# Decoder kernel on one core: convolution stage with lanes counted round, product rows kept in PSUM, and set-up work moved to other stages and queues

## The chip, the cores and the metric

The kernel runs on one core of a Trainium2 chip. The metric is the device time of one execution in microseconds, the median over several runs. The engines are TensorE (PE, with its weight loads shown apart as PEld), VectorE (DVE), ScalarE (ACT), GpSimd (POOL) and SyncE (SP), which here only issues DMAs. Names such as L1088 are lines of the kernel before.

## The reference, cut to what matters

The program is a decoder of six residual layers, each followed by a layer norm, over x of 8 batches x 256 tokens x 512 (float32): causal attention (here "mha"), a long convolution ("conv"), a mixture of experts ("moe"), grouped attention ("gqa"), cross attention ("cross") and a block-quantised feed-forward ("mx"). The change is in the second layer and in what surrounds it:

```python
def _L0_xattn_ref(k, v, q, ssm_kernel, D, head_dim):   # k = v = ctx_2048, q = x, head_dim = 8
    B, HD, L = k.shape                                  # 8, 256, 512
    H = HD // head_dim                                  # 32 heads of 8 lanes
    kv = jnp.einsum('bhil,bhjl->bijhl', k_, v_)         # 8 x 8 products of lanes
    kv_f = jnp.fft.rfft(kv, n=2 * L)
    kernel_f = jnp.fft.rfft(ssm_kernel, n=2 * L)
    y = jnp.fft.irfft(kv_f * kernel_f, n=2 * L)[..., :L]
    out = y + kv * D[None, None, None, :, None]
    out = jnp.einsum('bijhl,bhil->bjhl', out, q_)       # sum over i
x = _layernorm(x + _L0_xattn_ref(ctx_2048, ctx_2048, x, ...))
```

For each head the products of lanes i and j are convolved along the 512 positions with the head's taps, a gain times the product is added, and the result is weighted with lane i of q and summed over i. As k and v are the same tensor, product (i, j) is product (j, i), so 36 of 64 are enough.

## The kernel before, in words

The layers run one after another, each in its own stage with a barrier behind it. `attention` (L132) runs 8 batches as rounds. SP's part of a round loads x two batches ahead (L339), loads the residual rows (L370) and stores the batch before (L373), in this order in one queue. PE, DVE, ACT and POOL work through units of two heads.

`convolution` (L868) has three blocks. Block a (L893 to L931): SP loads x, PE transposes each of 16 tiles of 128 tokens, and DVE copies the 128x512 result into `qT` in one instruction (L931). Block b (L934 to L1110) is a loop over 32 heads, two buffers of everything, u = h % 2. For a head h:

- SP loads the Toeplitz strip of the taps (128 x 512, L977) and the keys (L979), and stores zeros into one part of `sorted_x` or `sorted_y` (L982, L984), which the moe stage needs zeroed.
- DVE adds the gain to the strip's diagonal (`add_gain`, L1070). ACT rounds the strip to its high half (L1036) and POOL subtracts to get the low half (L1013).
- POOL multiplies the lanes (`multiply`, L1005): 8 instructions, the a-th with lanes a to 7 against lane a, 36 products x 8 batches x 4 chunks of positions = 1152 elements a partition. ACT rounds them (L1038, 128x1152); DVE subtracts three of the four chunks for the low half (`split`, L1076, 128x864), POOL the fourth (`split_last_chunk`, L1019, 128x288).
- PE convolves (L1049 to L1054, by `mm3` at L92 to L94): 10 pairs of chunks x 3 products of halves = 30 matmuls of 288 columns into four PSUM banks `y_ps[:, u]`.
- DVE applies q (`apply`, L1079): 15 multiplies of PSUM by q into `terms` (L1088 with lane i of q against pairs i to 7; L1091 the mirrored ones, written with a step of 8 elements), then one `tensor_reduce` of 128x2048 elements over i, read with a step of 8 (L1096).

What orders the engines: POOL's loop is multiply(h), split_strip(h), split_last_chunk(h). ACT waits for y_full (PE done with head h-2) before it overwrites the strip. PE waits for all three low halves and for `y_freed`. DVE's loop is split(h+1), add_gain(h+2), apply(h). Block c (L1113 on) transposes back, adds x and normalises; it is the same in both kernels.

Of the kernel before, what the change touches and what calls it, by code (L numbers as in the profile page):

```python
# [131 lines left out]
def attention(nc, c, tag, kind, x_in, x_out, w):  # L132
# [7 lines left out]
    with ExitStack() as ctx:  # L140
# [76 lines left out]
        spare = sem("spare")  # L217

# [118 lines left out]
        def _(sp):  # L337
# [6 lines left out]
            def run(r):  # L344
# [518 lines left out]
PAIRS = CW * (CW + 1) // 2  # L863
PAIR0 = [sum(CW - j for j in range(i)) for i in range(CW)]
# [3 lines left out]
def convolution(nc, c, tag, x_in, x_out, kernels, gains, keys, sorted_x, sorted_y):  # L868

    with ExitStack() as outer:
# [3 lines left out]
        qT = sb("qT", [P, LC, B, CH, CW], F32)  # L887
# [4 lines left out]

        with ExitStack() as ctx:  # L893
            room = Room(nc, ctx, tag + "a")
            t_ps = room.ps("t_ps", [P, 2, LC, P], F32)
            x_batches = x_in.rearrange("(b t p) d -> b p t d", p=P, t=NT)
            x_loaded = [room.sem(f"x_loaded{u}") for u in range(2)]
            turned, copied = room.sem("turned"), room.sem("copied")
            block = ctx.enter_context(nc.Block())

            @block.sync
            def _(sp):
                for u in range(2):
# [20 lines left out]
            def _(dve):  # L924
                dve.sem_inc(copied, 2)
                with dve.Fori(0, N // 2) as i:
                    for u in range(2):
                        n = i * 2 + u
                        dve.wait_ge(turned, n + 1)
                        dst = qT[:, :, :, :, :].rearrange("p k b h i -> p k (b h i)")[:, :, bass.ds(n * P, P)]  # L930
                        nc.vector.tensor_scalar(dst, t_ps[:, u, :, :], 1.0, None, ALU.mult).then_inc(copied, 1)  # L931


        with ExitStack() as ctx:  # L934
            room = Room(nc, ctx, tag + "b")
            sb, sem = room.sb, room.sem
            gain = sb("gain", [P, CH], F32)
            diag = sb("diag", [P, P], F32)
            strip = sb("strip", [P, 2, D], F32)
            strip_hl = (sb("strip_hi", [P, 2, D], F32R), sb("strip_lo", [P, 2, D], F32R))  # L940
            k_sb = sb("k_sb", [P, 2, LC, B, CW], F32)
            kk = sb("kk", [P, 2, LC, B, PAIRS], F32)
            kk_hl = (sb("kk_hi", [P, 2, LC, B, PAIRS], F32R), sb("kk_lo", [P, 2, LC, B, PAIRS], F32R))
            terms = sb("terms", [P, LC, B, CW, CW], F32)
            zeros = sb("zeros", [P, 4, D], F32)
            zeros_ready, zeroed = sem("zeros_ready"), sem("zeroed")


            zero_x = sorted_x.rearrange("(m p q) d -> m p q d", p=P, q=4)
            zero_y = sorted_y[2 * TOKENS:2 * TOKENS + CH // 2 * P, :].rearrange("(m p) d -> m p d", p=P)  # L950
            assert zero_x.shape[0] == CH // 2 and 2 * TOKENS + CH // 2 * P >= UNITS * ROWS
            y_ps = room.ps("y_ps", [P, 2, LC, 512], F32)
            gain_in, diag_ready = sem("gain_in"), sem("diag_ready")
            strip_in = [sem(f"strip_in{u}") for u in range(2)]
            k_in = [sem(f"k_in{u}") for u in range(2)]
            gained, multiplied = sem("gained"), sem("multiplied")
            strip_hi, hi = sem("strip_hi"), sem("hi")
            lo, strip_lo, last_lo = sem("lo"), sem("strip_lo"), sem("last_lo")
            y_full, y_freed = sem("y_full"), sem("y_freed")
            own = sem("own")  # L960
            reduced = sem("reduced")
            block = ctx.enter_context(nc.Block())

            def all_heads(eng, step):
                with eng.Fori(0, CH // 2) as i:
                    for u in range(2):
                        step(i, u)

            @block.sync
            def _(sp):  # L970
                sp.dma_start(gain[:, :], row_of(gains, CH)).then_inc(gain_in, 16)

                def step(i, u):
                    h = i * 2 + u
                    sp.wait_ge(strip_lo, h + 1)
                    src = bass.AP(kernels.tensor, kernels.offset, [[PAD + D, CH], [1, P], [1, D]])
                    sp.dma_start(strip[:, u, :], src[bass.ds(h, 1)].rearrange("o p c -> (o p) c")).then_inc(strip_in[u], 16)  # L977
                    sp.wait_ge(multiplied, h + 1)
                    sp.dma_start(k_sb[:, u].rearrange("p k b i -> p (k b i)"),  # L979
                                 keys[bass.ds(h, 1)].rearrange("o p k b i -> (o p) (k b i)")).then_inc(k_in[u], 16)  # L980
                    if u == 0:
                        sp.dma_start(zero_x[bass.ds(i, 1)].rearrange("o p q d -> (o p) q d"), zeros[:, :, :]).then_inc(zeroed, 16)  # L982
                    else:
                        sp.dma_start(zero_y[bass.ds(i, 1)].rearrange("o p d -> (o p) d"), zeros[:, 0, :]).then_inc(zeroed, 16)  # L984
                sp.wait_ge(zeros_ready, 1)
                all_heads(sp, step)
                sp.wait_ge(zeroed, CH * 16)
# [1638 lines left out]
```

## Time and profile before

| | us |
|---|---|
| runs, median of 3 (lowest, highest) | 2838.16 (2826.15, 2844.03) |
| the profiled execution | 2833.39 |
| its span in the trace | 2831.4 |
| busy PE / DVE / POOL / ACT over the span | 2202.8 / 1858.6 / 1179.5 / 728.9 |
| granted TensorE clock, mean over the span | 0.876 |

Times are read within the span, which starts at 0. A granted clock of 1.0 is 2.4 GHz, 0.5 is 1.2 GHz. In a row of the timeline the first number is the start, the second the duration; a record of DVE reaches a little beyond the start of the next one.

### The profile page before, as it was taken

To read this page: it belongs to the slowest core of one execution; us is meant where nothing else is said; L and a number is where in the kernel's file an instruction comes from. 1 tells how busy PE (TensorE), PEld (TensorE's weight loads), DVE (VectorE), ACT (ScalarE), POOL (GpSimd) and SP (SyncE) were. 2 spreads that over 40 slices of the span, in tenths; PEclk is the share of its full clock that TensorE was granted. 3 is DMA by queue.
4 is the path that set the end of the run, shared out by engine and by line. 5 is a ranking of instruction groups with operands and counts; after the bars stand their busy time and mean duration, and the time that the engine had idled before them with its cause. 6 is when DMAs were issued, how large, how long until landed. Compare 5 with 4: busy or idle time off the path is not lost. (4 is left out here: it accounts for less than half of the span.)

```text
span 2831.4 us, 47252 instructions
## 1 busy us (share of the span) xinstructions
PE 2202.8 (78%) x14922; PEld 1767.0 (62%) x14923; DVE 1858.6 (66%) x3955; ACT 728.9 (26%) x2213; POOL 1179.5 (42%) x1803
## 2 busy tenths in 40 slices
PE   7999965666468999997998705888868989867776
PEld 6777744565368898986888703656547777643332
DVE  4666656999829767763444355777746666647897
ACT  3333311111113111112212102333323333322332
POOL 2433325555205555553444063555514444412333
PEclk9999977888559999998999857978769999989998
DMA  2001014333135333324342262110031111031111
GB/s 97 31 30 37 23 62 146 119 119 119 48 112 190 109 96 122 105 90 157 134 136 93 96 197 88 31 45 30 23 122 36 46 44 36 24 112 41 44 56 38
DMA packets 115886, 232.37 MB, mean 82 GB/s; under 512 B 12624, under 2 KB 33744, under 8 KB 113744
## 3 DMA queue, kind: packets, MB, share of 16 engines
q1 hardware_dynamic: 105936, 191.34, 20.6%
q0 software_dynamic: 9856, 39.85, 4.4%
q8 instruction: 49, 0.80, 0.1%
q14 instruction: 45, 0.37, 0.0%
HBM read 155.13 MB, written 76.02 MB: 82 GB/s over the span
## 5 line engine op out<-in xcount | busy, mean ns | idle before, releaser
L92 PE MATMUL moes_gu_ps<-moes_xT_hi,moes_wu_hi 128*128 128x256 f32 x704 | 203.2, 289 | 6.5 <-DVE moes_wd_lo L1761 6.5
L92 PE MATMUL convb_y_ps<-convb_kk_hi,convb_strip_hi 128*128 128x288 f32 x320 | 116.6, 364 | 117.2 <-DVE convb_kk_lo L1076 102.5
L93 PE MATMUL moes_gu_ps<-moes_xT_lo,moes_wu_hi 128*128 128x256 f32 x704 | 202.8, 288 | 0.0
L94 PE MATMUL moes_gu_ps<-moes_xT_hi,moes_wu_lo 128*128 128x256 f32 x704 | 202.5, 288 | 0.0
L393 POOL TENSOR_SCALAR mha_p_sb<-mha_p_sb,mha_rsum 128x128 f32<-128x128 f32 (+1 forms) x256 | 104.5, 430 | 227.2 <-DVE mha_rsum L755 227.1
L393 POOL TENSOR_SCALAR cross_p_sb<-cross_p_sb,cross_rsum 128x256 f32<-128x256 f32 x256 | 118.3, 484 | 175.3 <-DVE cross_rsum L755 175.3
L649 ACT ACTIVATE cross_p_sb<-cross_s_ps,cross_nmax 128x256 f32<-128x256 f32 x256 | 118.0, 473 | 216.0 <-DVE cross_nmax L749 215.9
L393 POOL TENSOR_SCALAR gqa_p_sb<-gqa_p_sb,gqa_rsum 128x128 f32<-128x128 f32 (+1 forms) x256 | 111.9, 437 | 145.1 <-DVE gqa_rsum L755 129.9
L92 PE MATMUL moee_gu_ps<-moee_xT_hi,moee_w_hi 128*128 128x256 f32 x504 | 146.6, 291 | 28.1 <-issue 28.1
L649 ACT ACTIVATE mha_p_sb<-mha_s_ps,mha_nmax 128x128 f32<-128x128 f32 (+1 forms) x256 | 104.4, 420 | 206.0 <-DVE mha_nmax L746 205.9
L92 PEld LDWEIGHTS convb_y_ps<-convb_kk_hi,convb_strip_hi 128*128 128x128 f32 x320 | 78.5, 245 | 124.4 <-issue 124.4
L649 ACT ACTIVATE gqa_p_sb<-gqa_s_ps,gqa_nmax 128x128 f32<-128x128 f32 (+1 forms) x256 | 104.3, 420 | 187.0 <-DVE gqa_nmax L746 187.0
L2312 PE MATMUL mxf_gu_ps<-mx_wT,mxf_xqT 128*128 128x512 bf16 x512 | 129.0, 399 | 24.6 <-DVE mxf_inner L2487 23.4
L92 PEld LDWEIGHTS moes_gu_ps<-moes_xT_hi,moes_wu_hi 128*128 128x128 f32 x704 | 139.1, 198 | 11.1 <-issue 7.1
L93 PE MATMUL moee_gu_ps<-moee_xT_lo,moee_w_hi 128*128 128x256 f32 x504 | 145.5, 289 | 0.0
L94 PE MATMUL moee_gu_ps<-moee_xT_hi,moee_w_lo 128*128 128x256 f32 x504 | 145.4, 289 | 0.0
L93 PEld LDWEIGHTS moes_gu_ps<-moes_xT_lo,moes_wu_hi 128*128 128x128 f32 x704 | 138.9, 197 | 2.9
L2268 POOL TENSOR_TENSOR mxf_fine<-mxf_inner,mxf_inverse 128x512 f32<-128x512 f32 x64 | 67.1, 1048 | 174.7 <-DVE mxf_inverse L2429 174.7
L94 PEld LDWEIGHTS moes_gu_ps<-moes_xT_hi,moes_wu_lo 128*128 128x128 f32 x704 | 138.5, 197 | 0.0
L1096 DVE TENSOR_REDUCE conv_oT<-convb_terms 128x2048 f32 (+1 forms) x32 | 126.2, 3944 | 7.0 <-DVE convb_terms L1088 7.0
L1322 DVE TENSOR_TENSOR moee_h_sb<-moee_g_sb,moee_gu_ps 128x256 f32<-128x256 f32 x63 | 26.5, 421 | 154.8 <-ACT moee_g_sb L1306 154.8
L92 PEld LDWEIGHTS moee_gu_ps<-moee_xT_hi,moee_w_hi 128*128 128x128 f32 x504 | 99.7, 198 | 32.0 <-issue 31.4
(467 smaller groups left out, 7288.2 us busy)
## 6 DMA issues: line engine op xcount, KB each, us to landing
moee_wraw<-in_moe_experts POOLq DMA_DIRECT2D x24, 768.0 KB, 6.0
sorted_x<-convb_zeros SPq DMA_DIRECT2D x16, 1024.0 KB, 5.3
moes_mx_w<-in_mx_weights SPq DMA_DIRECT2D x48, 256.0 KB, 2.7
moee_x_sb<-sorted_x SPq DMA_DIRECT2D x22, 512.0 KB, 3.9
sorted_y<-moee_o_sb SPq DMA_DIRECT2D x21, 512.0 KB, 3.0
moes_stage<-in_moe_shared SPq DMA_DIRECT2D x11, 768.0 KB, 4.3
convb_strip<-in_conv_kernels SPq DMA_DIRECT2D x32, 256.0 KB, 3.6
mx_quantised<-moes_mx_w SPq DMA_DIRECT2D x48, 128.0 KB, 1.7
```

Source lines behind the costliest of these rows:

```text
L92: nc.tensor.matmul(out, lhs[0], rhs[0], start=first, stop=False)
L93: nc.tensor.matmul(out, lhs[0], rhs[1], start=False, stop=False)
L94: return nc.tensor.matmul(out, lhs[1], rhs[0], start=False, stop=last)
L393: last = nc.gpsimd.tensor_scalar(p, p, rsum[:, u % 2, a, tt:tt + 1], out_scale, ALU.mult, ALU.mult)
L649: last = nc.scalar.activation(p_sb[:, u % PB, a, tt, 0:keys[tt]], s_ps[:, 2 * (u % 2) + a, place[tt]:place[tt] + keys[tt]], ACT.Exp, bias= ...
L1096: nc.vector.tensor_reduce(oT[:, :, :, bass.ds(h, 1), :].rearrange("p l b o j -> p l b (o j)"), terms[:, :, :, :, :].rearrange("p l b i j - ...
L1322: self.nc.vector.tensor_tensor(self.h_sb[:, f % 3, :], self.g_sb[:, f % 3, :], self.gu_ps[:, f % 3, 1, :], ALU.mult).then_inc(self.multipl ...
L2268: nc.gpsimd.tensor_tensor(fine[:, a, :].rearrange("p (b e) -> p b e", e=MXB), src.rearrange("p (b e) -> p b e", e=MXB), wide, ALU.mult).th ...
L2312: last = nc.tensor.matmul(gu_ps[:, j % 2, a, :].rearrange("p (t o) -> p t o", o=P), xqT[:, u, k, :], w, start=k == 0, stop=k == KC - 1)
```

## The change

1. Lanes counted round. Product row d holds lane i times lane i+d (mod 8) for all i: d = 0 to 3 whole rows of 64 (8 lanes x 8 batches), d = 4 half a row of 32. Still 288 columns x 4 chunks. The keys and q carry their first 3 lanes again behind the 8th, so 11 lanes are loaded; the order inside is lane, then batch. POOL's multiply is 2 instructions (128x1024 and 128x128), and POOL alone makes the low half (128x1152, `remainder`); DVE's split is gone.
2. DVE's part of a head is 8 instructions: a multiply of rows 1 to 3 into PSUM, behind the matmul's own columns (`far`, 3 rows); three multiplies into SBUF (`near`, 5 rows); four sums, each of which takes one input from PSUM and one from SBUF, each behind a wait for the one before. The reduce is gone. PE's wait for the banks is now for the head's last sum (`summed`).
3. Gain and halves of the taps are made once in block a on 32 partitions (POOL, ACT, POOL), stored to `strips` in DRAM by SP, and loaded per head as two strips of 128x512. ACT issues these two DMAs; SP issues the keys only. ACT first copies 3 lanes of `qT` (128x3072).
4. Block a's copy into `qT` is four instructions of 128x128 a tile, written with a step of 8 elements.
5. The zeros are written in the mha stage: three DMAs (1 MB, 1 MB, 0.5 MB) in each of its 8 rounds on SP's queue, behind the load of the residual rows.

The core of the diff:

```diff
@@ attention, SP, behind the load of xr_sb
+                    if zero:
+                        for m in range(2):
+                            sp.dma_start(rows_x[bass.ds(r.b, 1), m]..., zeros[:, :, :]).then_inc(zeroed, 16)
+                        sp.dma_start(rows_y[bass.ds(r.b, 1)]..., zeros[:, 0:2, :]).then_inc(zeroed, 16)
@@ convolution, block a, DVE
-                        nc.vector.tensor_scalar(dst, t_ps[:, u, :, :], 1.0, None, ALU.mult).then_inc(copied, 1)
+                        for k in range(LC):
+                            dst = qT[:, k, u * (CH // 2):(u + 1) * (CH // 2), 0:CW, bass.ds(b, 1)]...
+                            last = nc.vector.tensor_scalar(dst, t_ps[:, u, k, :]..., 1.0, None, ALU.mult)
@@ convolution, block b, POOL
+                def multiply(h, times, u):
+                    pool.wait_ge(k_in[u], times * 16 + 16)
+                    pool.wait_ge(lo, h + 1)
+                    nc.gpsimd.tensor_tensor(kk[:, u, :, 0:HALF * W]..., windows(k, 0, HALF), k[:, :, 0:W].unsqueeze(2)..., ALU.mult)
+                    nc.gpsimd.tensor_tensor(kk[:, u, :, HALF * W:COLS], k[:, :, 0:W // 2], k[:, :, W // 2:W], ALU.mult).then_inc(multiplied, 1)
+                def remainder(h, u):
+                    pool.wait_ge(hi, h + 1)
+                    pool.wait_ge(y_full, h + 1)
+                    nc.gpsimd.tensor_tensor(kk_hl[1][:, u], kk[:, u], kk_hl[0][:, u].bitcast(F32), ALU.subtract).then_inc(lo, 1)
+                with pool.Fori(0, CH // 2 - 1) as i:      # multiply(h+1) stands ahead of remainder(h)
...
@@ ACT
+                        act.wait_ge(y_full, h + 1)
+                        for a in range(2):
+                            act.dma_start(strip[a][:, u, :].bitcast(F32), rows[a][bass.ds(h, 1)]...).then_inc(strip_in[u], 16)
+                        act.wait_ge(multiplied, h + 3)
+                        nc.scalar.activation(kk_hl[0][:, u], kk[:, u], ACT.Copy).then_inc(hi, 1)
@@ PE
+                        pe.wait_ge(lo, h + 3)
+                        pe.wait_ge(strip_in[u], i * 32 + 32)
+                        pe.wait_ge(summed, h + 1)
@@ DVE
+                    dve.wait_ge(y_full, h + 3)
+                    nc.vector.tensor_tensor(far, y[:, :, 1:HALF, :], windows(q, 1, HALF - 1), ALU.mult)
+                    dve.wait_ge(summed, h + 2)
+                    nc.vector.tensor_tensor(into(0, [[STEP, HALF], [1, W]]), y, q[:, :, 0:W]..., ALU.mult)
+                    nc.vector.tensor_tensor(into(W, [[STEP, HALF], [1, B]]), y4..., q[:, :, W // 2:W]..., ALU.mult).then_inc(weighted, 1)
+                    nc.vector.tensor_tensor(terms[..., HALF * W + W // 2:HALF * W + W], y4, q[:, :, 0:W // 2], ALU.mult).then_inc(closed, 1)
+                    dve.wait_ge(weighted, h + 1)
+                    nc.vector.tensor_tensor(far, far, near[:, :, 1:HALF, :], ALU.add).then_inc(threes, 1)
+                    dve.wait_ge(threes, h + 1)
+                    nc.vector.tensor_tensor(ends, far[:, :, 0:2, :], ends, ALU.add).then_inc(twos, 1)
+                    dve.wait_ge(twos, h + 1)
+                    nc.vector.tensor_tensor(far[:, :, 2, :], far[:, :, 2, :], near[:, :, 0, :], ALU.add).then_inc(one, 1)
+                    dve.wait_ge(one, h + 1)
+                    nc.vector.tensor_tensor(out, a[0], a[1], ALU.add).then_inc(summed, 1)
```

The eight DVE instructions have, in this order, 768, 1024, 128, 128, 768, 512, 256 and 256 elements a partition; the first, fifth and seventh write PSUM. The last writes `oT` with a step of 256 elements.

## Rows read from the trace of the kernel before

**Rows 1.** Stretches: length, busy PE, PEld, DVE, ACT, POOL, clock, DMA share, GB/s.
```profile
0.00:414.00 414.00, 359.00 (x2752) 278.61 (x2753) 243.21 (x557) 127.68 (x534) 145.08 (x314) 0.95 0.13 43
...
437.40:450.60 13.20, 0.00 (x0) 0.00 (x0) 2.37 (x3) 2.42 (x3) 8.52 (x14) 0.50 0.54 171
450.60:728.80 278.20, 175.71 (x960) 168.85 (x960) 266.75 (x557) 51.94 (x61) 160.63 (x310) 0.83 0.33 113
```
**Rows 2.** Timeline of DVE, one head of the steady loop and the next one's start.
```profile
570.79 1.04 DVE L1076 TENSOR_TENSOR convb_kk_lo<-convb_kk,convb_kk_hi 128x864 fp32r<-128x864 f32 x1
...
572.01 0.42 DVE L1088 TENSOR_TENSOR convb_terms<-convb_y_ps,conv_qT 128x256 f32<-128x256 f32 x1
572.34 0.57 DVE L1091 TENSOR_TENSOR convb_terms<-convb_y_ps,conv_qT 128x224 f32<-128x224 f32 x1
572.74 0.40 DVE L1088 TENSOR_TENSOR convb_terms<-convb_y_ps,conv_qT 128x224 f32<-128x224 f32 x1
...
575.70 3.96 DVE L1096 TENSOR_REDUCE conv_oT<-convb_terms 128x2048 f32 x1 [0.22 <-DVE convb_terms L1088]
579.57 1.04 DVE L1076 TENSOR_TENSOR convb_kk_lo<-convb_kk,convb_kk_hi 128x864 fp32r<-128x864 f32 x1
```
**Rows 3.** Waits of 446 to 740 us: us in total, times, longest us.
```profile
PE convb_y_ps L92 <- DVE convb_kk_lo L1076: 102.5, 30, 5.0
```
**Rows 4.** Durations by shape over the span, DVE: count, then busy us, mean ns.
```profile
L1186 DVE TENSOR_TENSOR convc_r_sb<-convc_t_ps,conv_x_sb 128x512 f32<-128x512 f32 x16 | 11.1, 691 | 5.4 <-PE convc_t_ps L1166 3.3 <-DVE convc_y_sb L1199 1.0
L1316 DVE TENSOR_TENSOR moee_xT_lo<-moee_t_ps,moee_xT_hi 128x1024 fp32r<-128x1024 f32 x22 | 26.8, 1220 | 8.0 <-ACT moee_xT_hi L1301 8.0
L734 DVE TENSOR_TENSOR gqa_q<-gqa_qc_sb,gqa_qs_sb 128x256 bf16<-128x256 f32 x32 | 12.1, 438 | 0.0
L1091 DVE TENSOR_TENSOR convb_terms<-convb_y_ps,conv_qT 128x128 f32<-128x128 f32 x32 | 12.2, 381 | 0.0
```
**Rows 5.** Timeline of 715 to 780 us: the loop's last reduce.
```profile
733.16 3.81 DVE L1096 TENSOR_REDUCE conv_oT<-convb_terms 128x256 f32<-128x2048 f32 x1 [0.15 <-DVE convb_terms L1088]
```
**Rows 6.** Timeline of 400 to 470 us: start of the convolution's loop.
```profile
444.27 3.13 POOL L1005 TENSOR_TENSOR convb_kk<-convb_k_sb 128x256 f32<-128x256 f32 x8 [4.34 <-DMA convb_k_sb<-in_conv_keys]
448.68 1.71 POOL L1019 TENSOR_TENSOR convb_kk_lo<-convb_kk,convb_kk_hi 128x288 fp32r<-128x288 f32 x1
448.70 1.05 DVE L1076 TENSOR_TENSOR convb_kk_lo<-convb_kk,convb_kk_hi 128x864 fp32r<-128x864 f32 x1
450.64 0.60 PE L92 MATMUL convb_y_ps<-convb_kk_hi,convb_strip_hi 128*128 128x288 f32 x1 [14.71 <-POOL convb_kk_lo L1019]
457.10 0.42 DVE L1088 TENSOR_TENSOR convb_terms<-convb_y_ps,conv_qT 128x256 f32<-128x256 f32 x1 [0.51 <-PE convb_y_ps L94]
```
**Rows 7.** Durations by shape over the span, POOL.
```profile
L1876 POOL TENSOR_TENSOR moee_w_lo<-moee_wraw,moee_w_hi 128x1536 fp32r<-128x1536 f32 x21 | 73.7, 3512 | 1.7
L1013 POOL TENSOR_TENSOR convb_strip_lo<-convb_strip,convb_strip_hi 128x512 fp32r<-128x512 f32 x32 | 41.4, 1294 | 105.1 <-ACT convb_strip_hi L1036 105.1
L409 POOL TENSOR_TENSOR gqa_ks_sb<-gqa_k_sb,gqa_sin 128x64 f32<-128x64 f32 x16 | 5.5, 345 | 0.0
```
**Rows 8.** Timeline of 560 to 582 us: POOL and PE in the steady loop.
```profile
565.37 0.81 POOL L1019 TENSOR_TENSOR convb_kk_lo<-convb_kk,convb_kk_hi 128x288 fp32r<-128x288 f32 x1
566.14 3.14 POOL L1005 TENSOR_TENSOR convb_kk<-convb_k_sb 128x256 f32<-128x256 f32 x8
572.36 0.44 PE L93 MATMUL convb_y_ps<-convb_kk_lo,convb_strip_hi 128*128 128x288 f32 x1
572.60 0.44 PE L94 MATMUL convb_y_ps<-convb_kk_hi,convb_strip_lo 128*128 128x288 f32 x1
```
**Rows 9.** Durations by shape over the span, ACT.
```profile
L1038 ACT ACTIVATE convb_kk_hi<-convb_kk 128x1152 fp32r<-128x1152 f32 x32 | 36.9, 1152 | 8.7 <-POOL convb_kk L1005 8.7
```
**Rows 10.** DMA issues: count, KB each, median us to landing.
```profile
sorted_x<-convb_zeros SPq DMA_DIRECT2D x16, 1024.0 KB, 5.3
convb_strip<-in_conv_kernels SPq DMA_DIRECT2D x32, 256.0 KB, 3.6
```
**Rows 11.** SP's own waits of 0 to 440 us: us in total, times, longest us.
```profile
SPq L370 <- DVEq L782: 248.7, 7, 38.1
```

More of the change, by code:

```diff
@@ L217, in attention @@
         spare = sem("spare")
+        zero = zero_x is not None
+        if zero:
+            zeros = sb("zeros", [P, 4, D], F32)
+            zeros_ready, zeroed = sem("zeros_ready"), sem("zeroed")
+            rows_x = zero_x.rearrange("(b m p q) d -> b m p q d", b=B, p=P, q=4)
+            rows_y = zero_y[2 * TOKENS:2 * TOKENS + B * 2 * P, :].rearrange("(b p q) d -> b p q d", b=B, q=2)
+            assert rows_x.shape[1] == 2 and 2 * TOKENS + B * 2 * P >= UNITS * ROWS
         U = H // 2
@@ L862, with convolution @@
 CH, CW = 32, 8
-PAIRS = CW * (CW + 1) // 2
-PAIR0 = [sum(CW - j for j in range(i)) for i in range(CW)]
+CX = CW + CW // 2 - 1
 PAD = P - 1
-def convolution(nc, c, tag, x_in, x_out, kernels, gains, keys, sorted_x, sorted_y):
+def convolution(nc, c, tag, x_in, x_out, kernels, gains, keys, strips):
     with ExitStack() as outer:
@@ L945, in convolution @@
[L945 to L951, printed above, removed]
+            W = CW * B
+            HALF = CW // 2
+            COLS = HALF * W + W // 2
+            strip = (sb("strip_hi", [P, 2, D], F32R), sb("strip_lo", [P, 2, D], F32R))
@@ L962, in convolution, with windows @@
             block = ctx.enter_context(nc.Block())
[L964 to L967, printed above, removed]
+            def windows(ap, first, count):
+                return bass.AP(ap.tensor, ap.offset + first * B, [list(d) for d in ap.ap[:-1]] + [[B, count], [1, W]])
             @block.sync
             def _(sp):
[L971 to L987, printed above, removed]
@@ L989, in _ @@
+                with sp.Fori(0, CH // 2) as i:
+                    for u in range(2):
+                        h = i * 2 + u
+                        sp.wait_ge(multiplied, h + 1)
+                        sp.dma_start(k_sb[:, u].rearrange("p k i b -> p (k i b)"),
+                                     keys[bass.ds(h, 1)].rearrange("o p k i b -> (o p) (k i b)")).then_inc(k_in[u], 16)
             @block.gpsimd
@@ L1039, in _ @@
-                all_heads(act, step)
+                rows = [bass.AP(strips[a].tensor, strips[a].offset, [[PAD + D, CH], [1, P], [1, D]]) for a in range(2)]
+                nc.scalar.activation(qT[:, :, :, CW:CX, :], qT[:, :, :, 0:CX - CW, :], ACT.Copy).then_inc(wrapped, 1)
+                with act.Fori(0, CH // 2) as i:
+                    for u in range(2):
+                        h = i * 2 + u
+                        act.wait_ge(y_full, h + 1)
+                        for a in range(2):
+                            act.dma_start(strip[a][:, u, :].bitcast(F32), rows[a][bass.ds(h, 1)].rearrange("o p c -> (o p) c")).then_inc(strip_in[u], 16)
+                        act.wait_ge(multiplied, h + 3)
+                        nc.scalar.activation(kk_hl[0][:, u], kk[:, u], ACT.Copy).then_inc(hi, 1)
@@ L1056, in _ @@
-                all_heads(pe, step)
+                pe.sem_inc(y_full, 2)
+                with pe.Fori(0, CH // 2) as i:
+                    for u in range(2):
+                        h = i * 2 + u
+                        pe.wait_ge(lo, h + 3)
+                        pe.wait_ge(strip_in[u], i * 32 + 32)
+                        pe.wait_ge(summed, h + 1)
+                        for l in range(LC):
+                            for m in range(l + 1):
+                                blk = slice((l - m) * P, (l - m + 1) * P)
+                                last = mm3(nc, y_ps[:, u, l, 0:COLS], [s[:, u, blk] for s in strip],
+                                           [k[:, u, m, :] for k in kk_hl], m == 0, m == l)
+                        last.then_inc(y_full, 1)
@@ L1113, in convolution @@
+                with dve.Fori(0, CH // 2) as i:
+                    for u in range(2):
+                        head(i * 2 + u, u)
         with ExitStack() as ctx:
```

203 lines of the change are left out of this document (84 added, 119 removed).

## The prediction

> **What bounds the kernel now.** I read the stretches first. The convolution's loop over heads runs from 450.6 to 728.8 us; in these 278.2 us DVE is busy 266.75, PE 175.71 and POOL 160.63 [rows 1]. So this stretch is DVE's, whatever the page says of the whole span, where PE leads. The timeline of DVE confirms it: L1076 starts at 570.79 and again at 579.57, a period of 8.78 us a head, with no gap but the 0.22 us ahead of the reduce [rows 2]. Of the 8.78, L1076 and L1070 take 1.22 (570.79 to 572.01), the 15 multiplies with the wait 3.69 (to 575.70), the reduce 3.87 (to 579.57). The waits say the same from PE's side: 102.5 us of waiting for L1076, 30 times [rows 3]. L1076 is no slow producer; it stands behind the reduce in DVE's order.
>
> The reduce takes 3.96 us for 2048 elements, 1.93 ns each, while the 512-element sum L1186 takes 0.691 and the 1024-element one 1.220 [rows 2, 4], that is 0.158 + 1.033 ns an element. L1091, 0.57 us for 224 elements, is also above this line. Both step by 8 elements. The new instructions run in whole rows of 64, so I price them by the line.
>
> **DVE, part by part.** Removed: all 8.78. Added: eight instructions. A record reaches 0.09 us into the next one (256 elements: 0.42 long, next start after 0.33 [rows 2]), so behind one another without a wait each costs the line less 0.09; ahead of a wait it costs the whole line and the hop of 0.22.
> - 768 and 1024 elements: 0.865 + 1.13.
> - 128 and 128: 0.20 for the first; the fifth instruction waits for its end (0.29 + 0.22), so the pair takes 0.51.
> - 768, 512, 256, each ahead of a wait: (0.95 + 0.22) + (0.69 + 0.22) + (0.42 + 0.22) = 2.72.
> - 256 out to oT with a long step: 0.33 by the line, 0.50 at the reduce's rate; 0.40 because L1091's 224 elements took 0.40 start to start.
>
> Sum 5.63 us. The lower end: hops of 0.15 as at the last reduce [rows 5] and 0.33 for the last, 5.28. The upper end: no row shows DVE writing PSUM. If that runs at the reduce's 1.93 ns, 768 + 768 + 256 elements cost 0.90 ns more each, 1.61 us, and the sum is 7.24. I take the line, since reading PSUM costs nothing visible: a 256-element L1088, PSUM and SBUF in, took 0.42, and L734, both in SBUF, 0.438 [rows 2, 4]. Below the line there is nothing to win: no row with two inputs beats it.
>
> Here the Trainium skill speaks against the change (VectorE: DVE Perf Modes, "The TRN2 errata"): its table gives an instruction with a PSUM source 62 DVE cycles (65 ns) more fixed cost than one from SBUF only. By it the eight, all with a PSUM input, would cost up to 0.52 more, 6.15 us a head, 16 us a stage. The two rows just named show no surcharge, so I go by them. For PSUM writes the skill's page PSUM — Partial Sum Buffer ("Specifications (TRN2)") gives 1.04 ns an element outside the packed mode; by that the sum stays at 5.63.
>
> **PE.** The same 30 matmuls of 288 columns: 175.71 / 32 = 5.49 us a head at a granted clock of 0.83 [rows 1]. PE may start head h+2 only when DVE has ended head h. The ring over two heads is: hop to PE 0.25 (L1019's end, 448.68 + 1.71, to PE's start at 450.64), PE 5.49, hop to DVE 0.51 [rows 6], DVE 5.63: 11.9 us, 5.9 a head.
>
> **POOL.** It loses L1013 and the eight multiplies and gets 1024, 128 and 1152 elements a head. From 1536 elements in 3.512, 512 in 1.294 and 64 in 0.345 [rows 7], 2.17 ns an element: 2.40 + 0.48 + 2.68 = 5.56; with two semaphore hops of 0.15, 5.9. The lower end: the eight multiplies did 1152 elements in 3.14 [rows 8]; less six fixed costs of 0.206 (0.345 less 64 x 2.17 ns) that is 1.9 in place of 2.88, POOL 4.6. I take 5.9, since L409, also a multiply, lies on the line. DVE's split was worth 1.05 us; moved to POOL it costs 2.0 of these 5.56, hidden only while POOL stays under the ring.
>
> **ACT and the loads.** ACT gets two DMA issues a head for L1036 and keeps L1038, 1.152 [rows 9]. What stands behind them on ACT is L1038, and behind that POOL's remainder and PE: PE end, issues (at 0.5 each) 1.0, L1038 1.2, remainder 2.7, PE 5.5, some hops: 10.8 for two heads, 5.4. The strips: issues 1.0, landing 3.6 [rows 10], PE 5.5, hops 0.2: 5.2; a landing of 5.8 would make it 6.3. Both are under the ring, by little.
>
> **The period and the stage.** DVE 5.63, ring 5.9, POOL 5.9, loads 5.4. Three chains within 0.3 us do not feed each other without gaps, so I take 6.0 a head (5.5 to 6.5). Start: the first keys are now first in SP's queue, landing some 4 us into the stage; two multiplies and a remainder, 8.4, and hops give 13 us to the first matmul, as before (13.2 [rows 1]). ACT's copy of 3072 elements, some 2.8 us at L1038's rate or less, and the first strips lie beside it. End: PE 5.5, hop 0.5, DVE 5.6. New stage: 13 + 31 x 6.0 + 11.6 = 210.6 us. Old: 437.4 to 733.16 + 3.81 = 737.0 [rows 1, 5], 299.6 us. Saved: 89.
>
> **Block a.** Each of 16 tiles gets four 128-element copies with a step of 8 in place of one. L1091's 128 elements took 0.381 [rows 4]: four are 0.9 (overlapped, at the line) to 1.5 us for the 0.69 before, 16 times: 3 to 13 us more on DVE. Part of it lies in gaps in which DVE now waits for PE and the x loads: I take 4 us, 0 to 8. The taps' set-up and its two stores lie beside the x loads, nothing.
>
> **Mha.** SP gets 3 issues a round, 1.5 us, behind the residual load and ahead of the store of y; SP waited 248.7 us there in 7 rounds [rows 11]. 2.5 MB at 1 MB in 5.3 us [rows 10] is 13 us of transfer a round. Cover: x is loaded two batches ahead and y's buffer is reused a round later, about 45 us. I take 1 us, 0 to 4. If the cover were gone, 8 x 13 = 106 us.
>
> **Sum.** -89 + 4 + 1 = -84 us, from the profiled execution's 2833.4: 2749. That execution lies 4.8 us under the median of the runs shown, inside their spread; I leave 2749. The forecast's own range, with 5.5 to 6.5 a head, is 2730 to 2768.
>
> **Rivals.**
> - Clock. PE still pauses once a head and drops to its lower level more often than now. At 1.2 GHz matmuls start 0.24 us apart [rows 8], 30 take 7.2, PE alone sets 7.3 a head: stage 252, time 2791. For: 0.83 in the loop against 0.95 in mha [rows 1], with gaps between heads. Against: a slower PE fills its own gaps.
> - PSUM writes at the stepped rate: DVE 7.24, period 7.3, the same 2791. Against: the writes are in order, unlike the rows that are slow.
> - The other side: DVE and POOL shut each other out. L1019 took 1.71 beside L1076 and 0.81 alone [rows 6, 8]. If every POOL instruction waited like that for DVE's, a head would take 5.56 + 5.63 = 11.2: stage 372, plus 5: 2911. It decides from 8.7 us a head on, where the stage is as long as before, some 2.7 us of exclusion. Against: L1005's eight took 3.14 beside the multiplies and the reduce and 3.13 with DVE idle [rows 6, 8]; only L1076, with two SBUF inputs, did harm, and no new DVE instruction has two.
> - The zeros uncovered in mha: 2749 + 105 = 2854, also slower; the two-ahead loads speak against it.
>
> **Numbers.** Forecast 0.73; clock 0.11; PSUM writes 0.08; exclusion 0.03; zeros 0.02; 0.03 for a stall that I don't see, worth half the gain (2790). The range is 2722 (POOL and DVE at their lower ends and PE mostly at its higher level, 5.3 a head, and 5 us for the runs' spread) to 2798 (the first two rivals and the spread). A measurement of this kernel tells about 1%, 28 us, from no change. Faster by more: the forecast and most of the first two rivals, 0.92. Within 1%: 0.04. Slower: 0.04.
>
> **What would show it.** Right: first to last matmul about 31 x 6.0 + 5.5 = 192 us; the 768-element multiply into PSUM near 0.95 us; POOL's 1152 near 2.7 and its idle under 1 us a head; PE waiting partly for DVE's last sum, partly for POOL's remainder; mha still 414 us long. Wrong: a period of 7 or more, PSUM-writing instructions near 1.5 us, POOL's remainder well over 2.7 beside DVE, PE waiting for strips, or mha longer by 10 us or more.

## The result and the profile after

| | before, us | after, us |
|---|---|---|
| median (lowest, highest) | 2841.10 (2826.15, 2844.70), 4 runs | 2735.86 (2725.52, 2739.11), 4 runs |
| the profiled execution, its span | 2833.39, 2831.4 | 2735.39, 2733.8 |
| granted clock, mean over the span | 0.876 | 0.89 |

The ratio of after to before is 0.9633, 95% interval 0.9589 to 0.9677. Forecast were 2749 and faster. The stretches of the kernel after, with the columns of [rows 1]:

```profile
0.00:414.00 414.00, 358.85 (x2752) 278.69 (x2753) 243.42 (x557) 127.65 (x534) 146.38 (x315) 0.95 0.26 93
414.00:438.00 24.00, 12.96 (x64) 9.22 (x64) 16.13 (x64) 0.91 (x2) 1.71 (x2) 0.71 0.57 186
438.00:450.60 12.60, 0.00 (x0) 0.00 (x0) 0.00 (x0) 4.91 (x3) 7.92 (x6) 0.50 0.60 131
450.60:621.40 170.80, 137.09 (x960) 130.13 (x960) 154.76 (x246) 35.13 (x30) 161.74 (x91) 0.99 0.57 123
```

The loop from first to last matmul is 170.8 us long, for 278.2 before. DVE's busy time fell from 266.75 to 154.76 us, and POOL, with 161.74 us, is now the fullest engine. PE does the same 960 matmuls in 137.09 us instead of 175.71, with a granted clock of 0.99 instead of 0.83 over the stretch. In mha the DMA share doubled, 0.13 to 0.26, and the stage is still 414 us long: the zeros cost nothing there. Two heads of DVE and POOL (start, duration; to be held against [rows 2] and [rows 8]):

```profile
541.12 0.62 DVE L1095 TENSOR_TENSOR conv_oT<-convb_y_ps,convb_terms 128x256 f32 x1
541.84 0.97 DVE L1076 TENSOR_TENSOR convb_y_ps<-convb_y_ps,conv_qT 128x768 f32<-128x768 f32 x1
542.72 1.22 DVE L1078 TENSOR_TENSOR convb_terms<-convb_y_ps,conv_qT 128x1024 f32<-128x1024 f32 x1
543.85 0.28 DVE L1080 TENSOR_TENSOR convb_terms<-convb_y_ps,conv_qT 128x128 f32<-128x128 f32 x1
544.05 0.28 DVE L1082 TENSOR_TENSOR convb_terms<-convb_y_ps,conv_qT 128x128 f32<-128x128 f32 x1
544.25 0.96 DVE L1085 TENSOR_TENSOR convb_y_ps<-convb_y_ps,convb_terms 128x768 f32<-128x768 f32 x1
545.31 0.69 DVE L1089 TENSOR_TENSOR convb_terms<-convb_y_ps,convb_terms 128x512 f32<-128x512 f32 x1
546.03 0.43 DVE L1091 TENSOR_TENSOR convb_y_ps<-convb_y_ps,convb_terms 128x256 f32<-128x256 f32 x1
546.61 0.60 DVE L1095 TENSOR_TENSOR conv_oT<-convb_y_ps,convb_terms 128x256 f32 x1
547.11 0.97 DVE L1076 TENSOR_TENSOR convb_y_ps<-convb_y_ps,conv_qT 128x768 f32<-128x768 f32 x1
```

```profile
539.94 2.65 POOL L1013 TENSOR_TENSOR convb_kk_lo<-convb_kk,convb_kk_hi 128x1152 fp32r<-128x1152 f32 x1
542.67 2.28 POOL L1006 TENSOR_TENSOR convb_kk<-convb_k_sb 128x1024 f32<-128x1024 f32 x1
544.91 0.46 POOL L1008 TENSOR_TENSOR convb_kk<-convb_k_sb 128x128 f32<-128x128 f32 x1
545.33 2.66 POOL L1013 TENSOR_TENSOR convb_kk_lo<-convb_kk,convb_kk_hi 128x1152 fp32r<-128x1152 f32 x1
548.07 2.28 POOL L1006 TENSOR_TENSOR convb_kk<-convb_k_sb 128x1024 f32<-128x1024 f32 x1
```

POOL has hardly a gap: one head is 542.67 to 548.07. Over the loop DVE's L1076 starts at 457.0 for the first head and at 622.5 for the last, so the period is 165.5 / 31 = 5.34 us, against 8.78. DVE's eight instructions fill 5.27 of it (541.84 to 547.11). DVE ends a head at 541.12 + 0.62 = 541.74 and POOL at 539.94 + 2.65 = 542.59; PE goes on at 542.73. So POOL is last, by 0.85 us.

The 5.34 is a mean of two parts. Here is L1076 of the first, the twelfth and the thirty-first head:

```profile
457.00 0.97 DVE L1076 TENSOR_TENSOR convb_y_ps<-convb_y_ps,conv_qT 128x768 f32<-128x768 f32 x1 [19.93 <-PE convb_y_ps L94]
514.96 1.00 DVE L1076 TENSOR_TENSOR convb_y_ps<-convb_y_ps,conv_qT 128x768 f32<-128x768 f32 x1
617.30 0.97 DVE L1076 TENSOR_TENSOR convb_y_ps<-convb_y_ps,conv_qT 128x768 f32<-128x768 f32 x1 [0.18 <-PE convb_y_ps L94]
```

Up to the twelfth head the period is 57.96 / 11 = 5.27, DVE's own length: DVE begins late and works back to back until it has caught up with PE. From there it is 102.34 / 19 = 5.39, POOL's. So in the steady loop DVE is 0.12 us a head shorter than POOL, more than the 0.07 that the mean suggests.

The waits of PE in this stretch (us in total, times, longest) name both. The weight load's wait is put down to DVE's sum, but in the head above it starts at 542.72, behind POOL's end too; the matmul's line is the one to go by:

```profile
PE convb_y_ps L92 <- POOL convb_kk_lo L1013: 42.6, 25, 14.9
PEld convb_y_ps L92 <- DVE conv_oT L1095: 36.1, 27, 2.4
```

### The profile page after: what moved, and what is told of

It reads as the page before. It is cut to its first block and busy times, and to the rows that moved or that the text cites. A ratio compares the mean times of both kernels' runs of the same rounds, so it can differ in the third digit from the quotient of the medians.

```text
span 2733.8 us, 46573 instructions
## 1 busy us (share of the span) xinstructions
PE 2161.2 (79%) x14922; PEld 1727.1 (63%) x14923; DVE 1753.9 (64%) x3683; ACT 715.1 (26%) x2183; POOL 1183.2 (43%) x1579
## 3 DMA queue, kind: packets, MB, share of 16 engines
q1 hardware_dynamic: 100224, 184.75, 20.5%
## 5 line engine op out<-in xcount | busy, mean ns | idle before, releaser
L92 PE MATMUL convb_y_ps<-convb_kk_hi,convb_strip_hi 128*128 128x288 f32 x320 | 98.2, 307 | 48.5 <-POOL convb_kk_lo L1013 42.6
L1403 POOL TENSOR_TENSOR moes_mx_w<-moes_mx_w,moes_mx_magic 128x512 f32<-128x512 f32 x48 | 65.7, 1369 | 114.1 <-DVE moes_mx_magic L1396 113.9
L2301 PEld LDWEIGHTS mxf_gu_ps<-mx_wT,mxf_xqT 128*128 128x128 bf16 x512 | 47.5, 100 | 98.8 <-DVE mxf_inner L2476 43.9
```

The lines of the kernel that those rows point to most:

```text
L92: nc.tensor.matmul(out, lhs[0], rhs[0], start=first, stop=False)
L1403: g.tensor_tensor(w, w, m, ALU.add).then_inc(self.added, 1)
L2301: last = nc.tensor.matmul(gu_ps[:, j % 2, a, :].rearrange("p (t o) -> p t o", o=P), xqT[:, u, k, :], w, start=k == 0, stop=k == KC - 1)
```

## The experiments

Periods are those of one head, taken as above from the first to the last start of one DVE instruction over 31 heads. Single times are to be read with the spread of the runs above, some 14 us; the period is the finer measure.

**Which engine paces the loop after.** Three kernels take work from POOL, from DVE, and from both. In the first, ACT makes the row of squares and POOL's first multiply has 768 elements:

```diff
+ act.wait_ge(k_in[u], i * 16 + 16); act.wait_ge(lo, h + 1)
+ nc.scalar.activation(kk[:, u, :, 0:W], k_sb[:, u, :, 0:CW, :]..., ACT.Square).then_inc(squared, 1)
- nc.gpsimd.tensor_tensor(kk[:, u, :, 0:HALF * W]..., windows(k, 0, HALF), ..., ALU.mult)
+ nc.gpsimd.tensor_tensor(kk[:, u, :, W:HALF * W]..., windows(k, 1, HALF - 1), ..., ALU.mult)
```

> ACT makes the row of lane squares (128x256) with an activation, POOL's first multiply falls from 1024 to 768 elements; the result is the same. POOL's three instructions then take some 4.8 us a head in place of 5.34. Theory (POOL sets the pace, DVE with 5.27 stands just behind): the period of DVE's first instruction falls only to DVE's own 5.2 to 5.3, the stage by 2 to 4 us. Rival (DVE sets the pace): period stays at 5.34. Rival (ring of PE and DVE through the PSUM banks): stays at 5.34.

Measured: 2728.54 us in one run, period 5.27. POOL's three now take 1.83 + 0.47 + 2.67 = 4.97, and PE's waits (matmuls and weight loads together) go over to DVE's last sum:

```profile
its engine sat idle before it (us, times) until:
  DVE conv_oT L1102: 70.1, 60
  issue: 13.8, 1
  POOL convb_kk_lo L1015: 13.5, 1
```

So POOL paced the steady loop, and DVE, whose own 5.27 the period now is, stands just behind it. In the second kernel DVE's third sum is left out, with its wait:

```diff
- nc.vector.tensor_tensor(far[:, :, 2, :], far[:, :, 2, :], near[:, :, 0, :], ALU.add).then_inc(one, 1)
- dve.wait_ge(one, h + 1)
```

> Leaves out the third of the four sums (256 elements in PSUM) and the wait behind it, so the output lacks those terms. DVE's own time falls from 5.27 by 0.58 to 4.7 us a head. Theory (POOL sets the pace): period stays at 5.3 to 5.4, nothing gained. Rival (DVE sets it): 4.7 to 4.8, the stage 17 us shorter. Rival (ring of PE and DVE over two heads): falls by half of 0.58 to 5.05, 9 us shorter.

Measured: 2737.93 us, period 5.32: 0.58 us of DVE's path a head gained 0.02 a head, as POOL's pace asks. In the third kernel both edits stand:

> Both cuts: squares on ACT and the third sum left out (the output lacks those terms). Theory (POOL first, DVE just behind): period 4.8 to 4.9, the stage 14 to 17 us shorter than in the changed kernel, more than the two cuts apart give together (2 to 4 and 0). Rival (ring of PE and DVE): 4.85 to 5.05. Rival (something else, loads of keys or strips): stays above 5.1 with waits for DMA.

Measured: 2710.92 us, period 5.05. The 0.29 gained is more than the two together (0.07 + 0.02), as two neighbouring limits ask. The 4.8 to 4.9 was missed because POOL's 768 elements took 1.85 us: 1.85 + 0.47 + 2.66 = 4.98, so POOL paces this kernel too, and now and then it waits for the keys (2.6 us in all, 5 times). Its stretch of 500 to 560 us shows POOL busy for 57.55 of 60 us, at a granted clock of 1.00:

```profile
500.00:560.00 60.00, 50.03 (x356) 47.56 (x357) 55.06 (x83) 19.07 (x24) 57.55 (x37) 1.00 0.62 138
```

5.05 also lies within what was expected of the ring of PE and DVE, the way from PE to DVE and back over two heads. By the prediction's hops and the durations now measured that ring is (0.25 + 4.28 + 0.51 + 4.69) / 2 = 4.9 here. A fourth kernel tests the ring in the kernel after: of the three products of each pair of blocks the one of the strip's low half is left out, 20 matmuls a head.

> Leaves out the third of the three products of each pair of blocks (low part of the strip by high part of the keys): 20 matmuls a head in place of 30, so PE's work falls from about 4.0 to 2.7 us a head at the higher clock. Theory (POOL's pace): the period stays at 5.3 to 5.4, PE's wait for POOL grows from 1.2 to about 2.5 us a head, the clock in the loop may fall. Rival (the ring PE, DVE, PE over two heads): it falls by half of 1.3, to about 4.7 to 4.8, 17 to 20 us in all.

Measured: 2734.26 us, period 5.34. A third of PE's matmuls gone changes nothing, so PE and its ring don't pace the kernel after. The stretch from first to last matmul:

```profile
449.70:617.90 168.20, 115.52 (x640) 107.97 (x640) 153.40 (x245) 35.02 (x30) 160.84 (x91) 0.85 0.55 124
```

The 640 matmuls take 115.52 us, not two thirds of 137.09 (91.4): the clock fell from 0.99 to 0.85, while PE's idle time rose from 33.7 / 32 = 1.05 to 52.7 / 32 = 1.65 us a head.

**What the one SBUF input is worth.** The same kernel, with the three rows `far` in SBUF instead of PSUM. Count, sizes and order of DVE's instructions are unchanged; its four sums now read two SBUF operands:

```diff
+ far_sb = sb("far_sb", [P, 2, LC, (HALF - 1) * W], F32)
- far = y_ps[:, u, :, COLS:COLS + (HALF - 1) * W]...
+ far = far_sb[:, u]...
```

> The three product rows lie in SBUF (two buffers) in place of PSUM, so each of the four sums has two SBUF inputs; nothing else changes and the result is the same. Theory (two SBUF inputs shut out a POOL instruction that reads SBUF, and the other way round): DVE's sums, 2.5 us a head, and POOL's 5.34 can't overlap, so the period is 7.3 to 7.9 us, the stage 60 to 80 us longer, the kernel 2.2 to 2.9 per cent slower than the changed one and still not slower than before; the records of the sums or of POOL's instructions are stretched. Rival (PSUM is only a place to put them): period 5.3 to 5.4, time within 5 us.

Measured: 2842.10 us, ratio to before 1.0007 (0.9996 to 1.0018). The whole gain is lost; the period is 8.95. The direction was as expected and the size well over it. Heads go in turn: in one the sums run free, in the next they run beside POOL. The timeline of DVE and POOL, two sums of a free head and then a blocked one:

```profile
563.80 1.00 DVE L1086 TENSOR_TENSOR convb_far_sb<-convb_far_sb,convb_terms 128x768 f32<-128x768 f32 x1
564.90 0.69 DVE L1090 TENSOR_TENSOR convb_terms<-convb_far_sb,convb_terms 128x512 f32<-128x512 f32 x1
...
570.05 2.65 POOL L1014 TENSOR_TENSOR convb_kk_lo<-convb_kk,convb_kk_hi 128x1152 fp32r<-128x1152 f32 x1 [6.07 <-ACT convb_kk_hi L1038]
570.26 3.25 DVE L1086 TENSOR_TENSOR convb_far_sb<-convb_far_sb,convb_terms 128x768 f32<-128x768 f32 x1
572.77 2.82 POOL L1007 TENSOR_TENSOR convb_kk<-convb_k_sb 128x1024 f32<-128x1024 f32 x1
573.61 2.53 DVE L1090 TENSOR_TENSOR convb_terms<-convb_far_sb,convb_terms 128x512 f32<-128x512 f32 x1
...
576.42 2.79 POOL L1014 TENSOR_TENSOR convb_kk_lo<-convb_kk,convb_kk_hi 128x1152 fp32r<-128x1152 f32 x1
576.88 2.77 DVE L1096 TENSOR_TENSOR conv_oT<-convb_far_sb,convb_terms 128x256 f32 x1
```

In the free head the 768-element sum takes 1.00 us. Beside POOL's remainder it takes 3.25 and ends at 573.51, 0.81 us behind the remainder's end at 572.70: DVE does nearly all its work once POOL has ended. The 512-element sum grows from 0.69 to 2.53, the last one from 0.62 to 2.77. The means of the four sums over the 32 heads are 2.05, 1.50, 0.56 and 1.56 us in place of 0.96, 0.69, 0.43 and 0.60: 3.0 us a head more on DVE, and 5.27 + 3.0 = 8.3 of the 8.95; the rest is DVE's wait for PE, 38.3 us in all with the 19.7 ahead of the first head, so 0.6 a head. The multiplies, with one input in PSUM, keep their 1.21 and 0.28. POOL loses too: its two multiplies take 2.82 and 0.90 beside the sums, for 2.28 and 0.46 in the kernel after. The Trainium skill states this rule (SBUF — State Buffer, "Who interferes with whom"): a DVE instruction with two SBUF inputs contends with a GpSimd one that reads SBUF, the shared port pair is an exclusive lock, and the order of issue decides which of the two waits. These rows agree: the three blocked sums end 0.81, 0.55 and 0.44 us behind POOL's instruction, each a little less than the sum takes alone.

**What the other parts are worth.** First the strips: their halves are made once per head in the loop again (one load by SP, the high half on ACT, the low half on POOL):

```diff
+ sp.wait_ge(strip_lo, h + 1)
+ sp.dma_start(raw[:, u, :], <strip h>).then_inc(strip_in[u], 16)      # ahead of the keys
+ nc.scalar.activation(strip[0][:, u, :], raw[:, u, :], ACT.Copy).then_inc(strip_hi, 1)
+ nc.gpsimd.tensor_tensor(strip[1][:, u, :], raw[:, u, :], strip[0][:, u, :]..., ALU.subtract).then_inc(strip_lo, 1)
```

> Splits each head's strip again in the loop (SP loads one gained strip, ACT makes its high part, 0.6 us, POOL its remainder, 512 elements, 1.25 to 1.3 us) in place of loading both parts ready made. Theory (POOL's 5.4 us of back to back work set the pace): the period goes from 5.34 to 6.6 us a head, the loop gets 39 to 41 us longer, and PE waits for POOL longer by about 1.2 us a head. Rival (POOL is only one of three chains at the same length and the ring of PE and DVE or the loads have room to hide it): 5.3 to 5.6 us a head, under 8 us in all.

Measured: 2800.98 us, period 7.80, so 1.2 us a head beyond the theory, and further from the rival. POOL's timeline shows where:

```profile
542.46 1.28 POOL L1017 TENSOR_TENSOR convb_strip_lo<-convb_raw,convb_strip_hi 128x512 fp32r<-128x512 f32 x1
543.70 2.64 POOL L1020 TENSOR_TENSOR convb_kk_lo<-convb_kk,convb_kk_hi 128x1152 fp32r<-128x1152 f32 x1
547.59 2.28 POOL L1010 TENSOR_TENSOR convb_kk<-convb_k_sb 128x1024 f32<-128x1024 f32 x1 [1.25 <-DMA convb_k_sb<-in_conv_keys]
```

POOL waits 1.25 us for the keys. In SP's queue they stand behind the strip, and the strip's issue waits for POOL's L1017. The next kernel only swaps the two, keys first:

> The kernel that splits each strip in the loop, with SP issuing the keys ahead of the strip in place of behind it. That kernel took 7.80 us a head, POOL working 6.6 of them and waiting 1.2 for the keys. Theory (the extra over POOL's added 1.28 us was the keys' place in SP's queue): 6.6 to 6.8 us a head, POOL without idle. Rival (it comes from ACT's or the strips' chain): 7.4 us or more, with POOL waiting for ACT or for a strip.

Measured: 2758.87 us, period 6.56, POOL without a gap:

```profile
565.47 2.63 POOL L1020 TENSOR_TENSOR convb_kk_lo<-convb_kk,convb_kk_hi 128x1152 fp32r<-128x1152 f32 x1
568.17 2.26 POOL L1010 TENSOR_TENSOR convb_kk<-convb_k_sb 128x1024 f32<-128x1024 f32 x1
```

So the theory of POOL's pace holds: 1.28 us added cost 6.56 - 5.34 = 1.22 a head, 38 us in 31 periods. The order in SP's queue alone was worth 7.80 - 6.56 = 1.24 a head. Next the zeros, stored by SP in the loop again, with a fill of the zeros ahead of it, and not in mha:

```diff
+ sp.wait_ge(zeros_ready, 1)
+ sp.dma_start(zero_x[bass.ds(i, 1)]... if u == 0 else zero_y[bass.ds(i, 1)]..., zeros...).then_inc(zeroed, 16)
```

> Stores the zeros in the convolution's loop again, by SP, and not in mha. Theory (transfers are no bound in either place): period 5.3 to 5.4 us a head, mha 414 us as before, time within 5 us of the kernel after, plus up to 2 us at the loop's start for the fill of the zeros. Rival (the zeros' transfers, 0.625 MB a head, delay strips and keys): landing of strips over 5 us and a period over 5.6, 8 us or more in all. If the move of the zeros had cost the later stages their 11.5 us, these stages are here as long as in the kernel before.

Measured: 2741.13 us, period 5.57, the low strips landing in 5.6 us instead of 4.1 and the keys in 3.5 instead of 2.3 (the first two lines are of the kernel after); PE waited 21.2 us for strips, 13 times, for 2.2 us, once. The first stretch is mha with its old DMA share, the other the loop, 7.6 us longer than in the kernel after:

```profile
convb_strip_lo<-strips ACTq DMA_DIRECT2D x32, 256.0 KB, 4.1
convb_k_sb<-in_conv_keys SPq DMA_DIRECT2D x32, 176.0 KB, 2.3
convb_strip_lo<-strips ACTq DMA_DIRECT2D x32, 256.0 KB, 5.6
convb_k_sb<-in_conv_keys SPq DMA_DIRECT2D x32, 176.0 KB, 3.5
```
```profile
0.00:414.00 414.00, 359.25 (x2752) 278.89 (x2753) 243.18 (x557) 127.67 (x534) 145.17 (x314) 0.95 0.13 42
...
453.50:631.90 178.40, 142.42 (x960) 136.49 (x960) 154.18 (x246) 35.02 (x30) 161.94 (x91) 0.95 0.81 222
```

The theory that transfers bind nowhere fails; the rival is right, with a period just under its 5.6. The convolution ends at 638.3 us, 10.4 later than in the kernel after, of which 2.9 lie ahead of the first matmul. Mha took the zeros at no cost, the loop would not have. The other way round, one part alone in the kernel before, DVE's split of the keys moved to POOL:

```diff
- nc.vector.tensor_tensor(kk_hl[1][:, u, 0:LC - 1], kk[:, u, 0:LC - 1], kk_hl[0][:, u, 0:LC - 1]..., ALU.subtract).then_inc(lo, 1)
- nc.gpsimd.tensor_tensor(kk_hl[1][:, u, LC - 1], kk[:, u, LC - 1], kk_hl[0][:, u, LC - 1]..., ...)
+ nc.gpsimd.tensor_tensor(kk_hl[1][:, u], kk[:, u], kk_hl[0][:, u]..., ...)
```

> The kernel before with one part of the change alone: the remainder of the keys' products (1152 elements) wholly on POOL, DVE keeps the 15 multiplies and the reduce over eight rows. Theory (before, DVE's own work is the pace, and only what is taken off DVE counts): 8.78 less the 0.96 of DVE's split is 7.8 us a head, POOL's 3.15 + 1.29 + 2.66 = 7.1 fits under it; the loop is 30 us shorter, 28 percent of what the whole change saved there. Rival (the order of POOL's work becomes the bound, since the remainder now stands behind the strip's): 8.3 us a head or more, at most 15 us shorter.

Measured: 2812.60 us beside 2838.28 for before. From the first to the last reduce 461.7 to 707.9, period 7.94; in the unchanged kernel, profiled again below, 458.5 to 731.0, 8.79. The loop is 26 us shorter for 30 expected: the theory, a little less of it. So about a quarter of the 109 us, by which the convolution ends earlier, comes from what left DVE for POOL. The rest comes with the new multiplies and sums and with the taps' gain (`add_gain`), which left DVE as well; no run takes these apart.

**Whether the change costs later stages anything.** In the profile after, the convolution ends at 627.9 us instead of 737.0, 109.1 earlier, but the span is only 97.6 shorter. Two kernels were profiled again, unchanged, and the one with ACT's squares timed beside them.

> The kernel before, unchanged, profiled once more, as a control for the lengths of the stages that the change doesn't touch. If the 11.5 us that the later stages took back in the profile after are variation from run to run, the single stages of this run (shared, moee, gqa, cross, mx) differ from the first profile of before by as much: 2 to 8 us a stage, either sign, at another mean clock. If the change itself makes them longer, they agree here with the first profile within 1 or 2 us a stage. The convolution's loop: 8.8 us a head in both cases.

> The kernel after, unchanged, in more rounds and with another profile. Theory (the later stages vary from run to run): the loop again 5.3 us a head and 177 us from first matmul to DVE's end, ratio to before 0.960 to 0.966; the length from the convolution's last block to the end anywhere from 2088 to 2101 us. If the change itself lengthened the later stages by 11 us, that length is again 2099 to 2101.

> The kernel in which ACT makes the row of squares and POOL's first multiply has 768 elements, timed in more rounds. Theory (POOL sets the pace until DVE, 0.07 us a head behind it, does): 5.27 us a head, 2 us under the kernel after, which the runs hardly tell apart. Rival (the single run's 7 us were real): 6 to 8 us under it.

Measured: before again 2835.09; after again 2728.01 (2724.13 to 2736.86, 5 runs), ratio 0.9608 (0.9583 to 0.9633), period 5.34; ACT's squares 2725.42 (2722.30 to 2729.30, 5 runs), ratio 0.9597 (0.9573 to 0.9620), period 5.27. The last two are not told apart by time. From block c's first matmul to the start of the last store:

| kernel | us | length, us |
|---|---|---|
| before, before again, before with the split on POOL | 738.8 to 2828.0, 736.7 to 2829.6, 713.6 to 2807.5 | 2089.2, 2092.9, 2093.9 |
| after, after again, ACT's squares again | 629.7 to 2730.4, 632.5 to 2731.8, 625.9 to 2722.9 | 2100.7, 2099.3, 2097.0 |
| ACT's squares, DVE's third sum out, a third of the matmuls out | 623.9 to 2723.5, 632.1 to 2732.7, 627.5 to 2727.4 | 2099.6, 2100.6, 2099.9 |
| both edits; strips split, keys last and first | 618.1 to 2705.7, 706.9 to 2795.8, 665.8 to 2753.7 | 2087.6, 2088.9, 2087.9 |
| zeros in the loop, far rows in SBUF | 640.2 to 2736.1, 743.0 to 2839.3 | 2095.9, 2096.3 |

Part of it varies without the change. The moe stage's matmuls by expert, before, before again and after (a fence each; first and last start):

```profile
L94 PE MATMUL moee_o_ps<-moee_w_hi,moee_h_lo x126: 388/393/628, 1305.3 to 1613.1; 128*128 128x512 f32 x126
```
```profile
L94 PE MATMUL moee_o_ps<-moee_w_hi,moee_h_lo x126: 388/392/561, 1302.7 to 1616.4; 128*128 128x512 f32 x126
```
```profile
L94 PE MATMUL moee_o_ps<-moee_w_hi,moee_h_lo x126: 388/393/443, 1196.2 to 1509.7; 128*128 128x512 f32 x126
```

They span 307.8, 313.7 and 313.5 us: the first profile of before had the short form of a stage that comes in both, in one and the same kernel. Three kernels that hold all the later stages unchanged, and the zeros in mha, ran them in 2088 to 2089 us. Against this, the two profiles of the kernel after are both near 2100, and so are the four of the kernels nearest to it, with periods of 5.27 to 5.34: all six lie at 2097 to 2101, all eight others at 2088 to 2096. A short loop alone doesn't sort them, since both edits, with 5.05, has the shortest length of all; the zeros' place doesn't settle it either, since with the zeros in the loop the length is 2095.9, between the two. So some of the 11.5 us is variation; whether the change makes the long form likelier, and by what, stays open. The timed runs put little on it: the medians differ by 105.2 us in the first set and by 2838.28 - 2728.01 = 110.3 in the second, about what the loop saved, and the profiled run of the second set was with 2736.86 the longest of its five.

## Why the prediction was right

The bound before, the way it would go and the pieces of the stage were right; 2749 was 13 us too long. Part of that closeness is luck: the stage and what is ahead of it gave 25 us more than forecast, and 11.5 us of unforeseen time behind it hid half of this. The second set's median, 2728.01, lies 21 us under 2749, below the own range of 2730 to 2768 and inside the wide one. Step by step:

- **DVE's eight instructions**, 5.63: measured 5.27. The durations came as the line gave them (0.97, 1.22, 0.96, 0.69, 0.43), so writing PSUM costs hardly more than writing SBUF (the 768-element multiply took 0.98 on the mean here, and 0.95 with `far` in SBUF), and that rival falls: by the stepped rate the 768-element multiply would have taken 1.5 us. The hops were too dear: 0.10, 0.03 and 0.15 behind the last three waits (545.21 to 545.31, 546.00 to 546.03, 546.46 to 546.61) where 0.22 stood for each, and the pair of 128 took 0.40 (543.85 to 544.25), not 0.51. The last sum was too cheap, 0.60 long and 0.50 start to start for 0.40: its long step runs nearer the reduce's rate, as the upper end had it. The Trainium skill's table of fixed costs (VectorE: DVE Perf Modes, "The TRN2 errata") spoke for 6.15 us with PSUM sources; the rows don't show its surcharge: the 768-element sum took 0.96 with one input in PSUM and 0.95 with both in SBUF (the last three heads of the kernel with `far` in SBUF, where POOL had ended).
- **POOL**, 5.56 and two hops, 5.9: this is the term that was mis-sized and that decides, since POOL paces the steady loop. Its instructions took 2.27 + 0.46 + 2.66 = 5.39. Two of them reach 0.04 into the next one, and one hop is left, 0.08 from the remainder to the multiply that waits for it (542.59 to 542.67), so the head takes 5.39. In steady state POOL waited for no other engine: ACT's high half and PE's banks were ready before POOL came to them. The two hops of 0.15 were added to an engine that the others don't hold up; the waiting is on PE's side.
- **The ring of PE and DVE**, 5.9: PE took 137.09 / 32 = 4.28 us a head, not 5.49, with the granted clock at 0.99. With the old terms for the rest, (0.25 + 4.28 + 0.51 + 5.27) / 2 = 5.2, below POOL. The rival of a slower clock went the other way.
- **The period**, 6.0 (5.5 to 6.5): 5.34, just under the own range and at the lower bound that the wide range was built on (5.3). The 0.1 added for three chains that "do not feed each other without gaps" wasn't paid either: once DVE has caught up, the period is that of the slowest chain, 5.39.
- **Start and end of the stage**: first matmul 12.5 us after block b's first DMA (438.1 to 450.6), forecast 13. Stage 189.8 us (438.1 to 627.9) for 210.6 forecast; 31 x 0.66 = 20.5 of the 20.8 us is the period.
- **Block a**, +4: +0.7 (438.1 for 437.4). The copies took 16.13 us of DVE for 10.78, but DVE's gaps covered nearly all of it. **Mha**, +1: nothing; SP's wait there is unchanged against [rows 11], though the 1 MB of zeros landed in 7.7 us rather than the 5.3 of [rows 10], and x in 4.8 rather than 3.8:

```profile
SPq L379 <- DVEq L801: 248.6, 7, 38.1
```
```profile
sorted_x<-mha_zeros SPq DMA_DIRECT2D x16, 1024.0 KB, 7.7
mha_x_sb<-in_x SPq DMA_DIRECT2D x8, 512.0 KB, 4.8
```

- **Exclusion of DVE and POOL**, the rival on the other side with 11.2 us a head: not in the kernel after, for the reason given, that no sum has two SBUF inputs. The kernel with `far` in SBUF shows what it would have been: 8.95 us, past the 8.7 at which the gain is gone.
- **The sum**: the profiled execution came out 13.6 us under 2749. The stage gave 20.8 more than forecast, block a and mha 4 more, and the later stages took 11.5 back, of which nothing was foreseen.

## What to carry to other kernels

Where DVE and GpSimd work side by side, keep one operand of every DVE sum in PSUM: here where three rows of products lie decided over the whole gain, with the same instructions. Add up the back to back durations of each engine, take the largest as the period, and charge hops only to an engine that the trace shows arriving before its input. Read the period over the steady part of the loop: a mean from the first head on can hold a stretch in which a late engine catches up. Then look for the next engine before taking work off the first one: here DVE stood 0.12 us behind POOL, taking from POOL alone brought some 2 us, from DVE alone nothing, from both 0.29 us a head.

## What the runs showed of the hardware that was not expected

- The granted clock in the loop was 0.99 with 1.05 us of PE's idle time a head in the kernel after, 0.85 with 1.65 us when a third of the matmuls was left out, 0.83 before with (278.2 - 175.71) / 32 = 3.2 us. The mean pause doesn't order the kernels: with the strips split and the keys first it was longer, (208.0 - 150.09) / 32 = 1.81 us, and the clock 0.92. What decides stays open. In the kernel after PE's own work in the loop was 38.6 us shorter than before, which took the ring well under POOL's pace.

```profile
449.20:657.20 208.00, 150.09 (x960) 143.09 (x960) 155.74 (x246) 50.56 (x60) 199.79 (x122) 0.92 0.23 62
```

- Exclusion cost more here than DVE's lost time. With `far` in SBUF DVE lost 3.0 us a head to POOL, and PE and POOL then waited in turn: the period grew by 3.6 us, the clock in the loop was 0.77, and POOL was busy in only 179.31 of 282.7 us.

```profile
451.80:734.50 282.70, 163.78 (x960) 160.10 (x960) 248.98 (x246) 34.99 (x30) 179.31 (x91) 0.77 0.33 74
```

- POOL's multiply with one input repeated took 2.27 us for 1024 elements and 1.83 to 1.85 for 768, 1.7 ns for each element less, where the rows of before step by 2.17 ns [rows 7]. Taking work off POOL gave back less than its price by the line.
